# Two-layer graph network on one Trainium2 core: attention queries kept as three 16-bit parts, table and projection stages overlapped

## Chip, cores, metric

The kernel runs on one core of one Trainium2 chip, as one launch. The metric is the device time of one execution in microseconds. Before the change three runs took 6506.91, 6509.38 and 6517.25 us, so the median is 6509.38 us.

## The reference, cut to what matters

The graph has 6250 nodes with 256 features and 200,000 edges, sorted by destination node. The first layer is an attention with 8 heads of 32 features; the second is a relational layer with 16 relations. All arithmetic is in float32.

```python
h = jnp.maximum(_layernorm(x), 0.0)
Q = (h @ Wq).reshape(n, H, HD);  K = (h @ Wk)...;  V = (h @ Wv)...
score = einsum('ehd,ehd->eh', Q[dst], K[src]) / sqrt(HD)
score = score + relu(efeat @ W1 + b1) @ W2 + b2
m = segment_max(score, dst); ex = exp(score - m[dst]); denom = segment_sum(ex, dst)
out = segment_sum((ex / denom[dst])[:, :, None] * V[src], dst)
x = x + out.reshape(n, D) @ Wo + bo

h = jnp.maximum(_layernorm(x), 0.0)
all_msg = einsum('nf,rfo->rno', h, weight);  all_gate = einsum('nf,rf->rn', h, gate_weight)
msg = all_msg[rel_type, src] * norm * sigmoid(all_gate[rel_type, src])[:, None]
x = x + relu(segment_sum(msg, dst))
```

## The kernel before, in words

Nodes are cut into 49 blocks of 128, edges into 784 groups of 256 (two edges on each of 128 partitions). A *step* is one pair of a group and a block: since the edges are sorted by destination, 832 steps cover all pairs that meet. The work runs in five stages, one after the other with a barrier between them:

1. **Tables** (`edge_tables`): which group and which block each step has, the indices of its edges, and the penalties that keep the running maxima of different nodes apart. The sync engine loads the destinations, sources, types and weights of all edges; VectorE casts them and compares, TensorE turns them with one-hot matmuls, and all tables are stored to memory before the stage ends.
2. **Projections** (`node_projections`): seven batches of seven blocks. VectorE normalises a batch while TensorE works on the batch ahead of it; per block TensorE turns the normalised rows (`xT`, L654), and computes the queries (`qq`, L666) and the keys and values (`kv`, L668). ScalarE scales the queries into the tile `q` (L634) and puts keys and values into `kvo`, which goes to memory. The accumulator `att` is cleared by GpSimd (L552).
3. **Attention** (`attend`): 104 chunks of 8 steps. For each step GpSimd gathers the rows of keys and values of 256 edges (L919). ScalarE builds a one-hot matrix `pickT` of edges against nodes in two operations, `far_node` (`measure`, L956) and `pickT` (`pick`, L962), and TensorE multiplies it with the block's queries (`select`, L1055), so that each edge has its destination's query in `p_q`. VectorE multiplies that with the gathered keys (`dot`, L1144) and reduces (L1149). Eleven steps later it weighs the values (`weigh`, L1219), TensorE sums them by node with a second one-hot matrix (`add_up`, L1094), and VectorE adds the result to `att` (`add`, L1237). Between these steps TensorE runs a small network on the edge features of four steps at a time: `turn_ef` (L1028), `hidden` (L1035) and `mlp_out` (L1044), emptied by ScalarE (L934, L939, L946). Once a chunk, VectorE runs scans and a chain of small operations for the maxima (`scans`, `chain`, `drop`; L1157 to L1213) and rescales `att` (L1227).
4. **Messages** (`messages`), 49 blocks, and 5. **message sums** (`message_sums`), 784 groups.

Within a stage every engine runs its own list of instructions in the order in which the code writes it, and semaphores order the engines among each other. In attention TensorE's order in a step is: `select` of the next step, the part of the chunk's maxima that is due (`score`, `up`, `down`, `turn_drop`), the part of the edge network that is due, and `add_up` of the step twelve behind. The tile `dsts` holds the block-local destinations of four steps; the sync engine loads it in two halves, each behind a wait for `pickT` (L833).

A float32 matmul stands in the trace as two records, and so the four records of L1055 in a step are two matmuls of 128x256.

## Time and profile before

| What | Value |
|---|---|
| Median of three runs | 6509.38 us |
| The profiled execution | 6537.87 us, span 6536.0 us |
| TensorE busy | 4843.0 us (74%) |
| VectorE busy | 3434.5 us (53%) |
| ScalarE busy | 3313.2 us (51%) |
| GpSimd busy | 3269.9 us (50%) |
| Granted TensorE clock, mean | 0.854 |

The shares are means over five stages with different limits. They say which engines do much work, not which one a stage waits for; that is read from stretches inside a stage. Idle time of an engine that nobody waits for costs nothing. The matmul rows are partly modelled: a start is measured, an end is not.

### The profile page before, as it was taken

The numbers are of one execution on the slowest core, as the hardware profiler recorded it, in microseconds if no ns is written. First come the engines' busy times: TensorE is split into PE (matmuls) and PEld (weight loads), VectorE is DVE, ScalarE is ACT, GpSimd is POOL, SyncE is SP. The second block draws the span as 40 slices with busy tenths as digits, with TensorE's granted clock in tenths as the row PEclk, the third lists the DMA queues.
The fourth block names the chain that finished last, engine by engine and source line by source line (L and its number), as shares of the span: only waits on it lengthen the run. The fifth ranks groups of instructions, "written<-read, shape, count | busy, mean of one in ns | idle before, by whom it ended". The sixth has DMA issues, their size and how long they took to land. (4 is left out here: it accounts for less than half of the span.)

```text
span 6536.0 us, 106393 instructions
## 1 busy us (share of the span) xinstructions
PE 4843.0 (74%) x19812; PEld 2915.2 (45%) x19813; DVE 3434.5 (53%) x7946; ACT 3313.2 (51%) x8031; POOL 3269.9 (50%) x3311
## 2 busy tenths in 40 slices
PE   5889999999999999899799998444544445444545
PEld 3455555555555555555544444223333333333333
DVE  3278788888778878878833333222222222222224
ACT  1377777777777777777544443322223222222222
POOL 0155555555555555556500000666666666666565
PEclk8899999999999999999999999666666666666666
DMA  2467777776676767777644444322323233222223
GB/s 86 148 173 196 192 192 197 198 199 192 191 193 193 196 188 193 194 195 198 170 142 142 141 140 141 89 85 85 87 84 86 84 85 86 84 82 85 82 85 112
DMA packets 581918, 929.48 MB, mean 142 GB/s; under 512 B 116174, under 2 KB 418400, under 8 KB 581857
## 3 DMA queue, kind: packets, MB, share of 16 engines
q0 software_dynamic: 208384, 648.75, 35.5%
q1 hardware_dynamic: 373472, 280.04, 14.6%
q8 instruction: 23, 0.38, 0.0%
q14 instruction: 39, 0.31, 0.0%
HBM read 795.60 MB, written 132.88 MB: 142 GB/s over the span
## 5 line engine op out<-in xcount | busy, mean ns | idle before, releaser
L919 POOL DMA_INDIRECT kv_rows<-kv_d,idx x1664 | 1714.5, 1030 | 1265.7 <-PE sums L1094 690.5
L1677 PE MATMUL m_sums<-m_rows,m_oh 128*128 x3328 | 1182.8, 515 | 1271.2 <-issue 1003.6
L1614 POOL DMA_INDIRECT m_rows<-msg_d,m_idx x1568 | 1503.7, 959 | 958.7 <-issue 463.5
L1658 ACT ACTIVATE m_rows<-m_rows,m_norm 128x256 f32<-128x256 f32 x1568 | 710.7, 500 | 1737.2 <-DMA m_rows<-msg_d,m_idx 1617.6
L1677 PEld LDWEIGHTS m_sums<-m_rows,m_oh 128*128 128x128 f32 x3328 | 807.5, 258 | 1646.9 <-issue 1520.2
L1700 DVE TENSOR_TENSOR agg<-agg,m_sums 128x256 f32 x832 | 350.5, 421 | 1771.9 <-DMA kv_rows<-kv_d,idx 1025.2
L1094 PE MATMUL sums<-kv_rows,onehot 128*128 128x264 f32 x3328 | 960.3, 412 | 97.9 <-ACT onehot L976 63.3
L1055 PE MATMUL p_q<-q,pickT 128*128 x3328 | 903.3, 395 | 51.5 <-DVE prod L1144 22.7
L1094 PEld LDWEIGHTS sums<-kv_rows,onehot 128*128 128x128 f32 x3328 | 577.9, 193 | 510.1 <-issue 355.7
L939 ACT ACTIVATE hid<-p_hid,b1s 128x512 f32<-128x512 f32 x784 | 496.3, 684 | 555.2 <-PE p_hid L1035 319.5
L1055 PEld LDWEIGHTS p_q<-q,pickT 128*128 128x128 f32 x3328 | 631.4, 195 | 220.4 <-issue 129.1
L1547 PE MATMUL p_m<-wr,h1T 128*128 128x512 f32 x1568 | 710.9, 596 | 0.0
L1144 DVE TENSOR_TENSOR prod<-p_q,kv_rows 128x512 f32<-128x512 f32 x832 | 567.0, 682 | 76.4 <-DMA kv_rows<-kv_d,idx 34.8
L1219 DVE TENSOR_TENSOR kv_rows<-kv_rows,wgt 128x528 f32<-128x528 f32 x832 | 577.5, 694 | 36.9 <-issue 23.2
L1149 DVE TENSOR_REDUCE dots<-prod 128x16 f32<-128x512 f32 x832 | 571.0, 686 | 33.2
L969 ACT ACTIVATE far_dst<-t_iota,t_dst 128x128 f32<-128x128 f32 x1664 | 570.2, 393 | 0.4
L1237 DVE TENSOR_TENSOR att<-att,sums 128x264 f32 x832 | 352.7, 424 | 351.0 <-PE sums L1094 209.5
L1035 PE MATMUL p_hid<-efT,w1s 64*128 64x512 f32 x1568 | 452.8, 655 | 0.7 <-issue 0.7
L976 ACT ACTIVATE onehot<-far_dst,t_one 128x256 f32<-128x256 f32 x832 | 417.7, 502 | 68.4 <-PE sums L1094 49.0
L956 ACT ACTIVATE far_node<-dsts,t_node 128x256 f32<-128x256 bf16 x832 | 416.8, 501 | 12.8 <-DMA dsts<-dstrow_d 9.6
L962 ACT ACTIVATE pickT<-far_node,t_one 128x256 f32<-128x256 f32 x832 | 417.2, 501 | 0.1
L1388 POOL TENSOR_TENSOR x_res<-x_res,bos 128x256 f32<-128x256 f32 x49 | 35.6, 726 | 761.2 <-DMA x_res<-in_x_dram 724.2
(184 smaller groups left out, 4036.8 us busy)
## 6 DMA issues: line engine op xcount, KB each, us to landing
msg_d<-msg SPq DMA_DIRECT2D x196, 512.0 KB, 3.2
dsts<-dstrow_d SPq DMA_DIRECT2D x416, 128.0 KB
ef_raw<-in_edge_attr_dram SPq DMA_DIRECT2D x195, 256.0 KB
kv_rows<-kv_d,idx POOLq DMA_INDIRECT x1664
m_rows<-msg_d,m_idx POOLq DMA_INDIRECT x1568
kv_d<-kvo SPq DMA_DIRECT2D x49, 260.0 KB
pens<-pens_d SPq DMA_DIRECT2D x104, 96.2 KB
emlp<-mlp_d SPq DMA_DIRECT2D x104, 64.0 KB
```

The costliest lines, as they stand in the source:

```text
L919: pool.indirect_dma_start(rows[:, u, k, :], None, kv_d[:, :], bass.IndirectOffsetOnAxis(idx[:, half, c:c + 1], 0)).then_inc(gathered[u], 16)
L939: nc.scalar.activation(hid[:, k, :, :], p_hid[k][:, :].rearrange("p (g e) -> p g e", g=U), ACT.Relu, bias=b1s[:, half:half + 1]).then_inc( ...
L969: nc.scalar.activation(far_dst[:, k, :], t["iota"][:, :], ACT.Abs, scale=-1.0, bias=t["dst"][:, bass.ds(2 * s + k, 1)]).then_inc(fard_read ...
L1055: last = nc.tensor.matmul(p_q[u % 2][:, k * D:(k + 1) * D], pickT[:, u % PICKS, k * P:(k + 1) * P], q[:, bass.ds(b, 1), :], start=True, st ...
L1094: last = nc.tensor.matmul(sums[u % 2][:, 0:KV - D], onehot[:, u % HOTS2, k, :], rows[:, u % SLOTS, k, D:KV], start=(k == 0), stop=(k == 1))
L1144: nc.vector.tensor_tensor(prod[:, :, :], p_q[u % 2][:, :].rearrange("p (k d) -> p k d", k=2), rows[:, u, :, 0:D], ALU.mult).then_inc(prod_ ...
L1149: nc.vector.tensor_reduce(dots[:, x, :, u % R, :], prod[:, :, :].rearrange("p k (h c) -> p k h c", h=H), AX.X, ALU.add).then_inc(dots_done, 1)
L1219: nc.vector.tensor_tensor(v, v, wgt[:, x, :, u % R, :].unsqueeze(3).to_broadcast([P, 2, H, HD1]), ALU.mult).then_inc(weighed, 1)
L1547: last = nc.tensor.matmul(p_m[c % 4][:, :], hT[:, s, half, :], wr[:, half, 2 * c:2 * c + 2, :], start=(half == 0), stop=(half == 1))
L1614: pool.indirect_dma_start(rows[:, u, k, :], None, msg_d[:, :], bass.IndirectOffsetOnAxis(idx[:, u // HALF, c:c + 1], 0)).then_inc(gathered ...
L1658: last = nc.scalar.activation(rows[:, u, k, :], rows[:, u, k, :], ACT.Copy, scale=norm[:, bass.ds(2 * g + k, 1)])
L1677: last = nc.tensor.matmul(sums[u % BANKS][:, 0:D], onehot[:, u % HOTS, k, :], rows[:, bass.ds(slot, 1), k, :].rearrange("p a d -> p (a d)" ...
```

## The change

- **Queries in three parts.** `q` and `att` were two float32 tiles. They now share one tile `shelf` of bfloat16, with 50 slots of 768 numbers. The query of a block stands in it as three bfloat16 parts whose sum is the float32 value; the accumulator of block b lies in slot b and its query in slot b+1, so that sums overwrite a query that is no longer used. In the projections ScalarE writes the first part, and VectorE the remainder and the two other parts (`split`, `second`, `third`).
- **Select.** `far_node` and `pickT` are bfloat16, and `select` issues six bfloat16 matmuls (two halves, three parts each that add up in one bank of PSUM) in place of two float32 ones.
- **Add.** `att` isn't cleared. The addition becomes one operation that first multiplies the old value by `keep` of the step (0 at a block's first step, 1 otherwise).
- **Destination ring.** `dsts` holds two times four steps and is loaded by one transfer per four steps, behind a wait for steps that are four further back.
- **Tables.** VectorE starts when the destinations have landed, the other three arrays have their own waits, and casts are done in place. The loads of the first two batches of `x` and of the projection weights, and the normalising of the first batch, stand in this stage.
- **Penalties and lines.** The penalties are computed in the first iteration of the projections, one seventh at each block, and their stores and those of the lines stand in the projections too.
- **Next batch.** Its statistics and normalising start at blocks 0 and 4 of the batch ahead, and not at 1 and 5.

Stages 4 and 5 change only in the stride of `att`.

```diff
-            att = att_ctx.enter_context(nc.sbuf_tensor("att", [P, BLOCKS, H, HD1], F32, side="right"))
-            with nc.sbuf_tensor("q", [P, BLOCKS, D], F32) as q:
+            shelf = att_ctx.enter_context(nc.sbuf_tensor("shelf", [P, BLOCKS + 1, 3 * D], BF16, side="right"))
+            q = shelf[:, 1:BLOCKS + 1, :]
+            att = shelf[:, 0:BLOCKS, :].bitcast(F32)[:, :, 0:H * HD1]
...
-            sp.wait_ge(pads_set, 4)
-            for flat, to in ((dst, dst_i), (src, src_i), (edge_type, typ_i), (flat_w, nrm_f)):
...
+            load_edges(0, dst, dst_i, dst_in)
+            load_batch(sp, p, x, 0)
+            load_edges(1, src, src_i, src_in)
+            load_edges(2, edge_type, typ_i, typ_in)
+            load_edges(3, flat_w, nrm_f, nrm_in)
+            for i, m in enumerate((wq, wk, wv)):
+                sp.dma_start(p["w"][:, :, i * D:(i + 1) * D], m.rearrange("(c p) n -> p c n", p=P)).then_inc(p["w_in"], 16)
             sp.wait_ge(past_ready, 1)
...
+            load_batch(sp, p, x, 1)
+            sp.wait_ge(turned_taken, 4)
+            sp.dma_start(src_d, t_src[:, :]).then_inc(stored, 16)
+            sp.wait_ge(turned_taken, 8)
+            sp.dma_start(rel_d, t_rel[:, :]).then_inc(stored, 16)
+            sp.wait_ge(turned_taken, 12)
+            sp.dma_start(norm_d, t_norm[:, :]).then_inc(stored, 16)
+            full = TSTEPS // P
+            sp.wait_ge(turned_taken, len(jobs) - 4 + ST)
+            sp.dma_start(dstrow_d[0:full * P, :].rearrange("(c p) e -> p c e", p=P),
+                         dstrow[:, 0:full, :, :].rearrange("s c k p -> s c (k p)")).then_inc(p["stored"], 16)
+            sp.dma_start(dstrow_d[full * P:TSTEPS, :],
+                         dstrow[0:TSTEPS - full * P, full, :, :].rearrange("s k p -> s (k p)")).then_inc(p["stored"], 16)
+            sp.wait_ge(stored, 16 * 5)
...
-            pe.wait_ge(cast, 4)
-            pe.wait_ge(loaded, 16 * LOADS)
...
+            pe.wait_ge(dst_cast, 1)
...
+            dve.wait_ge(dst_in, 16 * 3)
-            nc.vector.scalar_tensor_tensor(out=rel_f[:, :, :], in0=typ_i[:, :, :], scalar=float(NPAD), in1=src_f[:, :, :],
-                                           op0=ALU.mult, op1=ALU.add).then_inc(cast, 1)
...
+            nc.vector.tensor_copy(dst_f, dst_i[:, :, :]).then_inc(dst_cast, 1)
+            dve.wait_ge(dst_cast, 1)
+            nc.vector.tensor_scalar(past[:, :], key[:, :], 1.0, None, ALU.add).then_inc(past_ready, 1)
+            nc.vector.tensor_scalar(step128[:, :], iota_s[:, :], float(P), None, ALU.mult)
+            nc.vector.tensor_copy(first_dst[:, :], dst_f[:, :, 0])
+            nc.vector.tensor_scalar(less_last[:, :], dst_f[:, :, GE - 1], -1.0, None, ALU.mult).then_inc(columns_ready, 1)
+            nc.vector.tensor_tensor(spread[:, :], dst_f[:, :, 0], dst_f[:, :, GE - 1], ALU.subtract).then_inc(columns_ready, 1)
+            dve.wait_ge(p["x_in"], 16 * X_LOADS)
+            for j in range(B):
+                nc.vector.bn_stats(p["stats"][:, j, :], p["xin"][:, j, :]).then_inc(p["stats_ready"], 1)
+            dve.wait_ge(p["stats_ready"], B)
+            for j in range(B):
+                nc.vector.bn_aggr(p["mv"][:, j, :], p["stats"][:, j, :]).then_inc(p["mv_ready"], 1)
...
+            nc.vector.memset(t["keep"][:, 0:1], 0.0)
+            nc.vector.tensor_tensor(t["keep"][:, 1:TSTEPS], nbase[:, 1:TSTEPS], nbase[:, 0:TSTEPS - 1], ALU.is_equal)
+            dve.wait_ge(p["std_ready"], 1)
+            nc.vector.reciprocal(p["rstd"][:, :, :], p["std"][:, :, :]).then_inc(p["rstd_ready"], 1)
+            dve.wait_ge(p["rstd_ready"], 1)
+            for j in range(B):
+                nc.vector.tensor_scalar(p["xn"][:, j, :], p["xin"][:, j, :], p["mv"][:, j, 0:1], p["rstd"][:, j, :],
+                                        ALU.subtract, ALU.mult).then_inc(p["xn_ready"], 1)
...
-            done(nc.vector.memset(pens[:, :, :], -BIG))
-            for st in range(ST):
-                rows = min(P, TSTEPS - st * P)
-                dve.wait_ge(drow_ready, st + 1)
...
             stores(0)
-            load(2)
+            load_batch(sp, p, x, 2)
+            full = TSTEPS // P
+            sp.wait_ge(pens_ready, ST)
+            sp.dma_start(pens_d[0:full * P, :].rearrange("(c p) e -> p c e", p=P), pens[:, 0:full, :]).then_inc(p["stored"], 16)
+            sp.dma_start(pens_d[full * P:TSTEPS, :], pens[0:TSTEPS - full * P, full, :]).then_inc(p["stored"], 16)
+            store_lines(0, H // 2)
+            sp.dma_start(line_d[:, :, 136:136 + R], lines[:, :, 9:9 + R]).then_inc(p["stored"], 16)
...
-            pool.memset(att[:, :, :, :], 0.0)
+            pool.memset(att[:, 0, :], 0.0)
...
+            def split(i, j):
+                n = B * i + j
+                first = isinstance(i, int) and i == 0
+                dve.wait_ge(q0_ready, n + 1)
+                nc.vector.scalar_tensor_tensor(out=qr[:, j, :], in0=qq[SLOT[j]][:, 0:D], scalar=HD ** -0.5, in1=q_part(0, n),
+                                               op0=ALU.mult, op1=ALU.subtract).then_inc(qr_ready, 1)
+                if not (first and j < 1):
+                    second(n - 1, (j - 1) % B)
+                if not (first and j < 2):
+                    third(n - 2, (j - 2) % B)
+            def second(n, j):
+                dve.wait_ge(qr_ready, n + 1)
+                nc.vector.tensor_copy(q_part(1, n), qr[:, j, :]).then_inc(q1_ready, 1)
+            def third(n, j):
+                dve.wait_ge(q1_ready, n + 1)
+                nc.vector.tensor_tensor(q_part(2, n), qr[:, j, :], q_part(1, n), ALU.subtract)
             def iteration(i, more):
                 for j in range(B):
+                    split(i, j)
+                    if isinstance(i, int) and i == 0:
+                        penalties(j)
...
+            def penalties(st):
+                rows = min(P, TSTEPS - st * P)
+                d = drow[0:rows, st, :]
+                if st >= 2:
+                    dve.wait_ge(pens_ready, st - 1)
+                nc.vector.tensor_tensor(differs[0:rows, st % 2, 1:GE], d[:, 1:GE], d[:, 0:GE - 1], ALU.not_equal).then_inc(differs_ready, 1)
+                nc.vector.tensor_scalar(pens[0:rows, st, 258:258 + GE], d, drow[0:rows, st, 0:1], -BIG, ALU.not_equal, ALU.mult)
+                nc.vector.tensor_scalar(pens[0:rows, st, 514:514 + GE], d, drow[0:rows, st, GE - 1:GE], -BIG, ALU.not_equal, ALU.mult)
+                dve.wait_ge(differs_ready, st + 1)
+                nc.vector.tensor_scalar(pens[0:rows, st, 1:GE], differs[0:rows, st % 2, 1:GE], -BIG, None, ALU.mult).then_inc(pens_ready, 1)
...
-                    nc.scalar.activation(q[:, bass.ds(n, 1), :].rearrange("p a d -> p (a d)"), qq[s][:, 0:D], ACT.Copy,
-                                         scale=HD ** -0.5)
+                    nc.scalar.activation(q[:, bass.ds(n, 1), 0:D].rearrange("p a d -> p (a d)"), qq[s][:, 0:D], ACT.Copy,
+                                         scale=HD ** -0.5).then_inc(q0_ready, 1)
...
+                    wait(pe, qr_ready, n + 1 - BACK[j])
...
-        dsts = sb("dsts", [P, U, 2 * P], BF16)
-        far_node = sb("far_node", [P, 2 * P])
-        pickT = sb("pickT", [P, PICKS, 2 * P])
+        dsts = sb("dsts", [P, 2, U, 2 * P], BF16)
+        far_node = sb("far_node", [P, 2 * P], BF16)
+        pickT = sb("pickT", [P, PICKS, 2 * P], BF16)
...
-            def load_dsts(i, pair):
-                if not first(i):
-                    sp.wait_ge(pick_ready, U * i + 2 * pair + 2 - U)
-                two = dstrow_d[bass.ds(U * i + 2 * pair, 2), :].rearrange("(a s) e -> a (s e)", a=1)
-                sp.dma_start(dsts[:, 2 * pair:2 * pair + 2, :].rearrange("p s e -> p (s e)"),
-                             two.to_broadcast([P, 4 * P])).then_inc(dsts_in[pair], 16)
+            def load_dsts(m, x):
+                if not (isinstance(m, int) and m < 2):
+                    sp.wait_ge(pick_ready, U * (m - 1))
+                four = dstrow_d[bass.ds(U * m, U), :].rearrange("(a s) e -> a (s e)", a=1)
+                sp.dma_start(dsts[:, x, :, :].rearrange("p s e -> p (s e)"), four.to_broadcast([P, 2 * P * U])).then_inc(dsts_in[x], 16)
 
...
-                        load_dsts(m + 1, 0)
-                        load_dsts(m + 1, 1)
+                        load_dsts(m + 1, (v + 1) % 2)
...
-                    last = nc.tensor.matmul(p_q[u % 2][:, k * D:(k + 1) * D], pickT[:, u % PICKS, k * P:(k + 1) * P],
-                                            q[:, bass.ds(b, 1), :], start=True, stop=True)
+                    for part in range(3):
+                        last = nc.tensor.matmul(p_q[u % 2][:, k * D:(k + 1) * D], pickT[:, u % PICKS, k * P:(k + 1) * P],
+                                                q[:, bass.ds(b, 1), part * D:(part + 1) * D].rearrange("p b d -> p (b d)"),
+                                                start=(part == 0), stop=(part == 2))
...
-                to = acc[:, bass.ds(b, 1), :]
-                nc.vector.tensor_tensor(to, to, sums[u % 2][:, 0:KV - D].unsqueeze(1), ALU.add).then_inc(added, 1)
+                to = att[:, bass.ds(b, 1), :].rearrange("p b e -> p (b e)")
+                nc.vector.scalar_tensor_tensor(out=to, in0=to, scalar=t["keep"][:, bass.ds(s, 1)], in1=sums[u % 2][:, 0:KV - D],
+                                               op0=ALU.mult, op1=ALU.add).then_inc(added, 1)
```

The first place is TensorE in the attention stage, the third step of four: `p_q` is the bank of the selected queries, `pickT` the one-hot matrix, `p_hid` and `p_mlp` belong to the edge network. Before:

```order
L693 TENSOR_LOAD t_steps
L1055 ISA
L1055 MATMUL p_q1<-q,pickT 128x256 x2
L1044 MATMUL p_mlp<-hid,w2s 32x256 x4
L1028 MATMUL p_hid0<-t_ident,ef_raw 128x128 x4
L693 TENSOR_LOAD t_steps
```

and now:

```order
L784 TENSOR_LOAD t_steps
L1143 ISA
L1143 MATMUL p_q1<-shelf,pickT 128x256
L1143 ISA
L1143 MATMUL p_q1<-shelf,pickT 128x256
L1143 ISA
L1143 MATMUL p_q1<-shelf,pickT 128x256 x4
L1131 MATMUL p_mlp<-hid,w2s 32x256 x4
L1115 MATMUL p_hid0<-t_ident,ef_raw 128x128 x4
L784 TENSOR_LOAD t_steps
```

Nothing but the select itself differs: six matmuls for two, and three register instructions for one.

The second place is VectorE at the start of the tables. Before:

```order
L367 CAST t_iota<-iota_i 128x128
L368 CAST t_node<-iota_g 128x1
L369 CAST dst_f<-dst_i 128x1792
L370 CAST src_f<-src_i 128x1792
L371 CAST iota_gf<-iota_g 128x7
L372 CAST iota_s<-iota_i 128x836
L373 TENSOR_SCALAR last_blk<-dst_i 128x7
L374 SCALAR_TENSOR_TENSOR rel_f<-typ_i,src_f 128x1792
```

and now (`xin`, `stats` and `mv` are the first batch of `x`, its statistics and its mean and variance):

```order
L428 TENSOR_SCALAR last_blk<-dst_i 128x7
L429 TENSOR_TENSOR key<-last_blk,iota_gf 128x7
L432 TENSOR_SCALAR passed<-iota_s,key 128x836 x6
L432 TENSOR_SCALAR passed<-iota_s,key 16x836
L434 CAST dst_i<-dst_i 128x1792
L436 TENSOR_SCALAR past<-key 128x7
L437 TENSOR_SCALAR step128<-iota_s 128x836
L438 COPY first_dst<-dst_i 128x7
L439 TENSOR_SCALAR less_last<-dst_i 128x7
L440 TENSOR_TENSOR spread<-dst_i 128x7
L443 BN_STATS stats<-xin 128x6 x7
L446 BN_AGGR mv<-stats 128x2 x7
```

The three long casts stand behind the comparisons (`passed`) that TensorE waits for, or later still.

## Rows read from the trace of the kernel before

**Rows 1.** The page: TensorE's busy tenths in 40 slices, and its granted clock.

```profile
PE   5889999999999999899799998444544445444545
PEclk8899999999999999999999999666666666666666
```

**Rows 2.** Stretches by stage: us, busy of PE, PEld, DVE, ACT, POOL, clock, DMA share, GB/s.

```profile
0.00:113.08 113.08, 53.47 (x236) 38.82 (x237) 43.16 (x94) 12.26 (x27) 3.05 (x16) 0.86 0.25 66
113.08:269.42 156.34, 139.52 (x490) 84.03 (x490) 41.64 (x154) 62.27 (x204) 12.45 (x2) 0.95 0.37 130
269.42:3265.00 2995.58, 2679.93 (x13560) 1607.94 (x13561) 2393.32 (x5179) 2177.55 (x5521) 1715.08 (x1676) 0.97 0.70 192
```

**Rows 3.** Groups of 1000 to 2500 us: count, busy us, mean ns, idle before.

```profile
L1055 PE MATMUL p_q<-q,pickT 128*128 x1680 | 450.3, 391 | 15.5 <-DVE prod L1144 9.4 <-ACT pickT L962 5.2 <-issue 0.6
L1055 PEld LDWEIGHTS p_q<-q,pickT 128*128 128x128 f32 x1680 | 316.9, 193 | 94.7 <-issue 48.7
...
L1237 DVE TENSOR_TENSOR att<-att,sums 128x264 f32 x420 | 178.2, 424 | 185.5 <-PE sums L1094 119.2 <-remote 58.6 <-issue 6.8
...
L1207 DVE SCALAR_TENSOR_TENSOR top<-pens,ends,top 64x256 f32<-64x256 bf16 x53 | 26.0, 491 | 1.9
...
L1213 DVE TENSOR_TENSOR fwd<-p_soft,top 64x256 f32<-64x256 f32 x53 | 22.1, 416 | 1.8
```

**Rows 4.** TensorE, in order of time: start, us, what.

```profile
2034.76 1.03 PE L1055 MATMUL p_q<-q,pickT 128*128 x4
2035.72 0.64 PE L1044 MATMUL p_mlp<-hid,w2s 128*32 128x256 f32 x8
```

**Rows 5.** VectorE in order of time, where the edge network has ended.

```profile
3219.22 0.41 DVE L1237 TENSOR_TENSOR att<-att,sums 128x264 f32 x1
...
3221.49 0.42 DVE L1237 TENSOR_TENSOR att<-att,sums 128x264 f32 x1
```

**Rows 6.** TensorE in the projections, one block.

```profile
134.03 1.03 PE L666 MATMUL qq<-w_qkv,hT 128*128 128x256 f32 x4
134.90 1.88 PE L668 MATMUL kv<-w_qkv,hT 128*128 128x512 f32 x4
...
136.83 1.03 PE L666 MATMUL qq<-w_qkv,hT 128*128 128x256 f32 x4
```

**Rows 7.** TensorE in the tables.

```profile
24.36 5.37 PE L290 MATMUL count<-passed,ones 128*128 128x418 bf16 x14 [24.36 <-DVE passed L385]
...
53.25 6.07 PE L306 MATMUL turned<-t_ident,rel_f 128*128 128x128 f32 x28
59.25 3.96 PE L306 MATMUL turned<-t_ident,nrm_f 128*128 128x128 f32 x28
```

**Rows 8.** Loads of weights for the count, and the granted clock of 25 to 26 us.

```profile
24.67 0.15 PEld L290 LDWEIGHTS count<-passed,ones 128*128 128x128 bf16 x1 [0.20 <-issue]
25.02 0.15 PEld L290 LDWEIGHTS count<-passed,ones 128*128 128x128 bf16 x1 [0.20 <-issue]
...
25.00:26.00 1.00, 1.00 (x4) 0.45 (x3) 0.00 (x0) 0.00 (x0) 0.00 (x0) 1.00 0.00 0
```

**Rows 9.** All engines in order of time, tables.

```profile
14.78 0.23 DVE L367 CAST t_iota<-iota_i 128x128 f32<-128x128 int32 x1 [14.66 <-DMA nrm_f<-in_edge_weight_dram]
...
20.20 4.02 DVE L385 TENSOR_SCALAR passed<-iota_s,key 128x836 bf16<-128x836 f32 x7
...
69.67 0.58 DVE L421 SCALAR_TENSOR_TENSOR goes_on<-joint,moved 1x418 f32<-1x418 f32 x1 [25.98 <-PE count L318]
...
81.15 0.37 ACT L352 ACTIVATE dstrow<-turned 68x256 bf16<-68x256 f32 x1
...
109.78 0.77 SPq L261 DMA_DIRECT2D line_d<-lines  x1
```

**Rows 10.** All engines in order of time, start of the projections.

```profile
113.08 1.64 POOL L551 MEMSET kvo<- 128x1848 f32 x1 [109.46 <-POOLq L117]
...
126.96 2.08 PE L666 MATMUL qq<-w_qkv,hT 128*128 128x256 f32 x4
```

262 lines of the change are left out of this document (136 added, 126 removed).

## The prediction, made before the changed kernel ran

> **What bounds the kernel now.** I read the page first. Its slices show five stages: a slow start, a long plateau in which TensorE is busy nine tenths and more at a granted clock of 0.9, and from the 26th slice on a part with the clock at 0.6 [rows 1]. Then I cut the span at the barriers. Tables take 113.08 us, projections 156.34, attention 2995.58 [rows 2]; the rest, 3271 us, is stages 4 and 5, in which the change touches a stride alone. I leave those at their time.
>
> Attention is 832 steps, so 2995.58 / 832 = 3.60 us a step. TensorE is busy 2679.93 us of it (89%), VectorE 2393.32 (80%), ScalarE 73%, GpSimd 57% and the DMA engines 70% [rows 2]. TensorE is what a step waits for most of the time: VectorE's `add` sat idle 185.5 us before 420 instances, 119.2 of them until TensorE's sums [rows 3]. But it is not alone. Where the edge network has ended and TensorE has little to do, two additions stand 3221.49 - 3219.22 = 2.27 us apart and VectorE has no gap between them [rows 5]: that is its own pace without the chunk's scans. With these its busy time is 2393.32 / 832 = 2.88 us a step. So TensorE can give up at most 3.60 - 2.88 = 0.72 us a step before VectorE's work alone fills it, and less in practice, since the two wait for each other.
>
> The tables are a chain: VectorE starts at 14.78, when the last of four arrays has landed, TensorE at 24.36, the last table leaves ScalarE at 81.15, and SP issues its last store at 109.78 [rows 7, 9]. The projections are TensorE's: 139.52 of 156.34 us busy, one block every 136.83 - 134.03 = 2.80 us, but the first product only at 126.96, which is 13.9 us after the stage begins at 113.08 [rows 2, 6, 10].
>
> **Select, the large term.** A float32 record of 256 columns takes (134.90 - 134.03) / 4 = 0.2175 us [rows 6]; the select's four records then hold the array for 0.87 us, and the next work stands 2035.72 - 2034.76 = 0.96 behind its start [rows 4], the rest being a start that stays. The new select has six bfloat16 records of 256 columns. The only bfloat16 matmuls of the trace are the 14 of the count: 25.02 - 24.67 = 0.35 us for 418 columns, 0.84 ns a column [rows 8], or 0.215 us for 256. That would be as long as the float32 record. The granted clock reads 1.00 there [rows 8], but I don't believe it: the two runs of 28 equal records of 128 columns at L306 took 6.07 and 3.96 us one behind the other [rows 7], so the first one still ran at the lower level (1.2 GHz), after a TensorE that had been idle until 24.36. There a float32 column costs 6.07 / 28 / 128 = 1.69 ns, twice the count's 0.84. So a bfloat16 column costs half a float32 record's at either level, and the new record 0.2175 / 2 = 0.109 us. Six make 0.65, which is 0.22 less than 0.87. Over 832 steps that is 180 us. The bounds are six records of 0.109 (180 us gained) and of 0.215 (1.29 us for 0.87, so 349 us lost). I take the first.
>
> Three register instructions for one stand on TensorE's sequencer. They run while the array works on the matmuls ahead; I cost them at nothing, and if the cover fails at 0.05 us each they cost up to 0.1 us a step.
>
> **What is late next in attention.** TensorE's busy time falls to 2680 - 180 = 2500 us. VectorE's `add` becomes an operation with a scalar: such a one of 256 elements takes 491 ns against 416 for the plain one [rows 3], so 0.07 us more a step, 2.95 in all. At 3.60 - 0.22 = 3.38 us a step VectorE is then 87% busy. TensorE waits 316 us in the stage today (2996 - 2680), and it will wait more often for a VectorE or a ScalarE that is 7 points fuller. I choose 0.04 us a step for that, 33 us in all; the ends are nothing and the whole 180. What remains is 147 us.
>
> The longer destination ring frees SP from a wait behind `pickT` and halves the number of these transfers. ScalarE's `far_node` hardly ever waits for them, so I count nothing, as I do for bfloat16 `far_node` and `pickT`, whose elements are as many as before. Clearing `att` ran on GpSimd beside the first loads; nobody waited for it.
>
> **Tables.** The destinations are the first of four arrays of equal size, and the fourth landed at 14.78, so I put the first at 8, with 6 and 12 as ends. From VectorE's start to `passed` lie 20.20 - 14.78 = 5.4 us [rows 9], mostly casts that now stand behind; 0.5 stays. `passed` itself takes 4.02. TensorE so starts at 12.5 in place of 24.36, 12 us earlier. From there to the last table it runs as before, and the last ScalarE write comes at 69.5 for 81.5. The new work of VectorE here (statistics and normalising of a batch, `keep`, some 9 us) fits into the 25.98 us for which it waits before `goes_on` [rows 9]. The penalties, their stores and those of the lines, which filled 81.5 to 110.5, are gone, and the stores that stay awaited are the early ones. The stage ends near 71 for 113.08: 42 us, with 30 and 47 as ends.
>
> **Projections.** The first batch is normalised, its weights have landed, and only GpSimd's fill of 1.64 us [rows 10] and the first turn stand ahead of the first product: 2.4 us for 13.9, so 11.5 us gained. After that the stage stays TensorE's at 2.80 us a block. VectorE gets three operations for each of 49 blocks (about 1.2 us by rows of that width, 0.4 us each [rows 3]) and the penalties, at 1.2 us in each of the first seven. It is busy 41.64 us of 156.34 today [rows 2], and 115 us after, over some 145. In the first batch 1.2 + 1.2 us and its share of the next batch come to 3.1 us a block against 2.80, so the first batch may lose 2 us; the earlier normalising of the next batch gives back about as much at six seams. SP's line stores stand between stores of `kvo`, whose ring is seven blocks, 19.6 us. I count zero, from 6 us lost to 3 gained.
>
> **Sum.** 147 + 42 + 11.5 = 200 us. The profiled execution took 6537.87 us, of which 1.87 lie around the span; it becomes 6338. It was 28.5 us over the median of 6509.38, and by the same distance I predict 6310.
>
> **Rivals.**
> - *VectorE takes over.* For it speaks that it is busy 80% now and has 2.95 us of work in a step to come. If it kept all of its waits (602 us, 0.72 a step) the step would be 3.67 and nothing would be gained in attention; most of these are waits for TensorE [rows 3], so they shrink. I price this case at a third of the 180: 60 + 53 gained, 6396.
> - *TensorE's waits shrink too.* A third of its 316 us of waits goes as ScalarE, with smaller outputs and an SP that doesn't stand behind it, keeps ahead: 180 + 105 gained in attention, 6171. Against it: ScalarE has the same instructions, and its durations follow element counts.
> - *The bfloat16 record is as slow as the count's reads.* This ends on the other side: 6 x 0.215 = 1.29 for 0.87, 0.42 x 832 = 349 us lost, less 53 of the first stages: 6805. It decides from a record of (0.87 + 53 / 832) / 6 = 0.156 us on. Against it stand the two rates of L306.
> - *Loads of weights show.* Each record has its own load, 0.15 us for bfloat16 [rows 8], longer than the new matmul of 0.109. If it were not hidden, the select would cost 6 x 0.259 = 1.55 us, 0.68 more, and the kernel 566 - 53 = 513 us more: 7022. Against it: the float32 records stand 0.2175 apart although each has a load of 193 ns [rows 3, 6], so these loads overlap matmuls that fill the same rows of the array. The Trainium skill, "TensorE: Matmul & The Clock Gate", Part 3 (The mechanism), says that a load overlaps running matmuls only where the row groups differ, which is this rival; the trace speaks against it.
> - *The overlap in the first stages fails*, by a wait on the first batch that holds VectorE up: 40 us less, 6350. It lies inside the first case's range.
>
> **How the numbers follow.** The forecast has 0.70, the last of the rivals included, with a range of its own of 6265 to 6360. VectorE taking over has 0.16, the larger gain 0.08, the slow record 0.04, loads that show 0.01, and 0.01 is left for an attention that doesn't move while the first stages do not either. The range is 6225 to 6400: it takes in the takeover's price and the near part of the larger gain. About 0.2%, 13 us, is what a measurement of this kernel can tell from no change. Faster has 0.94, within 0.2% 0.01, slower 0.05.
>
> **What would show it.** In the changed profile the tables' barrier should stand near 71 us and the first product near 73; attention should be some 150 us shorter, its step 3.42 us; the select's records 0.109 us apart; VectorE at 86% or 87% in attention; stages 4 and 5 at 3271 us. A record pitch over 0.15 would make the forecast wrong outright. A right pitch with a stage of over 2900 us would show that VectorE or ScalarE has taken what TensorE gave.

## The result, and the profile after

The changed kernel takes 6485.16 us (median of 10 runs, 6457.60 to 6496.84) where the kernel before, timed beside it, takes 6515.98. The ratio is 0.9949, with a 95% interval of 0.9932 to 0.9965: about 31 us faster. A repetition (e5) gave 0.9953 (0.9935 to 0.9971). The forecast was 6310, some 200 us faster, and its range ended at 6400. The direction was right, and most of the gain did not come.

The page of the changed kernel, as in [rows 1]: TensorE's busy tenths, VectorE's, the granted clock, and three groups of section 5.

```profile
span 6477.2 us, 110596 instructions
PE   8788888888888888888799998445444445444445
DVE  6488888888888888888833333222222222222224
PEclk9899999999999999999899999666666666667666
L1143 PE MATMUL p_q<-shelf,pickT 128*128 x4992 | 718.4, 281 | 70.3 <-DVE prod L1233 33.6
L1143 PEld LDWEIGHTS p_q<-shelf,pickT 128*128 128x128 bf16 x4992 | 476.8, 100 | 333.8 <-issue 191.2
L1326 DVE SCALAR_TENSOR_TENSOR shelf<-shelf,t_keep,sums 128x264 f32 x832 | 402.4, 484 | 344.9 <-remote 215.4
```

Against [rows 1] TensorE's nines of the attention have become eights. The stretches by stage show where that went (columns as in [rows 2]): tables, projections, attention, the rest.

```profile
0.00:63.40 63.40, 44.47 (x236) 31.27 (x237) 41.39 (x89) 12.62 (x28) 7.58 (x17) 0.93 0.42 136
63.40:207.50 144.10, 140.15 (x490) 84.10 (x490) 84.95 (x307) 60.44 (x202) 1.90 (x2) 0.98 0.38 132
207.50:3237.00 3029.50, 2576.66 (x15264) 1476.41 (x15264) 2442.59 (x5203) 2182.19 (x5545) 1726.09 (x1676) 0.95 0.67 190
3237.00:6477.20 3240.20, 1952.42 (x5486) 1177.39 (x5486) 945.90 (x2496) 1051.51 (x2255) 1534.83 (x1617) 0.74 0.33 101
```

The last cut of [rows 2] stood at 3265, 16 us too early. These are the kernel before's two stretches with the cut behind its last addition:

```profile
269.42:3281.00 3011.58, 2692.39 (x13600) 1615.96 (x13600) 2404.56 (x5203) 2186.58 (x5545) 1715.08 (x1676) 0.97 0.69 191
3281.00:6536.00 3255.00, 1957.60 (x5486) 1176.40 (x5486) 945.10 (x2496) 1052.07 (x2255) 1539.32 (x1617) 0.74 0.34 101
```

The tables take 49.7 us less and the projections 12.2 less. Attention takes 17.9 us more, although TensorE is busy 115.7 us less in it: its waits have grown from 319 us (3011.58 - 2692.39) to 453. The clock column falls from 0.97 to 0.95.

The select itself came out as forecast. This is TensorE in order of time, and it is the counterpart of [rows 4]:

```profile
2011.43 0.82 PE L1143 MATMUL p_q<-shelf,pickT 128*128 x6
2012.18 0.64 PE L1131 MATMUL p_mlp<-hid,w2s 128*32 128x256 f32 x8
```

The next work stands 0.75 us behind the select's start, where it stood 0.96 behind it before, so the six records hold TensorE 0.21 us less a step. The question for the runs is why 832 such steps don't show.

### The profile page after: what moved, and what is told of

Read it like the earlier page. It is cut to its first block and busy times, and to the rows that moved or that the text cites. A ratio compares the mean times of both kernels' runs of the same rounds, so it can differ in the third digit from the quotient of the medians.

```text
span 6477.2 us, 110596 instructions
## 1 busy us (share of the span) xinstructions
PE 4713.7 (73%) x21476; PEld 2769.2 (43%) x21477; DVE 3514.8 (54%) x8094; ACT 3306.8 (51%) x8030; POOL 3270.4 (50%) x3312
## 5 line engine op out<-in xcount | busy, mean ns | idle before, releaser
L1183 PE MATMUL sums<-kv_rows,onehot 128*128 128x264 f32 x3328 | 976.1, 418 | 144.2 <-ACT onehot L1063 79.9
L1143 PE MATMUL p_q<-shelf,pickT 128*128 x4992 | 718.4, 281 | 70.3 <-DVE prod L1233 33.6
L1143 PEld LDWEIGHTS p_q<-shelf,pickT 128*128 128x128 bf16 x4992 | 476.8, 100 | 333.8 <-issue 191.2
L1326 DVE SCALAR_TENSOR_TENSOR shelf<-shelf,t_keep,sums 128x264 f32 x832 | 402.4, 484 | 344.9 <-remote 215.4
L1122 PE MATMUL p_hid<-efT,w1s 64*128 64x512 f32 x1568 | 466.2, 673 | 0.8 <-issue 0.8
L1043 ACT ACTIVATE far_node<-dsts,t_node 128x256 bf16<-128x256 bf16 x832 | 416.5, 501 | 12.6 <-DMA dsts<-dstrow_d 8.2
L1525 DVE TENSOR_SCALAR msg<-p_m,gate 128x256 f32<-128x256 f32 x392 | 171.8, 480 | 457.2 <-PE p_m L1637 454.6
```

The lines of the kernel that those rows point to most:

```text
L1143: last = nc.tensor.matmul(p_q[u % 2][:, k * D:(k + 1) * D], pickT[:, u % PICKS, k * P:(k + 1) * P], q[:, bass.ds(b, 1), part * D:(part + 1 ...
L1183: last = nc.tensor.matmul(sums[u % 2][:, 0:KV - D], onehot[:, u % HOTS2, k, :], rows[:, u % SLOTS, k, D:KV], start=(k == 0), stop=(k == 1))
```

## The experiments

Each run stands against the kernel before on its own chip, in five rounds. That kernel's median lay between 6392 and 6504 us from chip to chip, so between chips only ratios are compared. The changed kernel itself ran again on e5's chip alone: where another run is called faster or slower than it, its ratio is set against 0.9953 from there, or 0.9949 from the first comparison. 0.001 is 6.5 us. A *chunk* below is eight steps. Its length is worked out from the trace, as the distance from one `prod` to the eighth behind it, over 88 chunks in the middle of the attention. The time at the low clock is added up from the clock's entries in the trace, from 350 to 3150 us. It is 201 us in the changed kernel's first trace and 116 in that of the kernel before, where the expectations name 213 and 123.

**The addition, and TensorE's load.** The first four share a chip. e1 puts the plain addition into the changed kernel, e4 puts an operation with a factor into the kernel before. e2 and e3 change the number of parts in the select.

```diff
 e1  -scalar_tensor_tensor(out=to, in0=to, scalar=t["keep"][:, s], in1=sums, op0=mult, op1=add)
     +tensor_tensor(to, to, sums, add)
 e2  -for part in range(3):   +for part in range(1):
 e3  -for part in range(3):   +for part in (0, 1, 2, 0):
 e4  (kernel before)
     -tensor_tensor(to, to, sums, add)
     +scalar_tensor_tensor(out=to, in0=to, scalar=t["one"][:, 0:1], in1=sums, op0=mult, op1=add)
```

> The changed kernel with VectorE's old form of the addition to att (two operands, no factor from keep); the clearing of a row at the first step of a block is left out, and the divisor in the next stage is held at 1 or more so that its numbers stay finite. Measured so far: the changed kernel stands at 0.9949 of the kernel before, 31 us faster, where 200 were forecast. Theory A (the addition is on the path): the new form takes 484 ns for 424, 60 ns x 832 = 50 us, so this run should be 35 to 50 us faster than the changed kernel, ratio near 0.988. Theory B (TensorE's saved time is eaten by a lower clock) and theory C (TensorE's semaphores come late, and the waits on them don't shrink with the select): VectorE idles 5 us in each chunk of 28.7, the 60 ns lie in that slack, and at most 15 us are gained, ratio 0.993 to 0.996.

Measured: 0.9970 (0.9954 to 0.9986). The plain addition shows no gain in the changed kernel, so theory A falls for it. The changed kernel did not run on this chip, but e11 below says the same of the float32 form.

> The changed kernel with one of the three parts of a query multiplied in the select (two records a step for six; the rest of the query is left out). It takes another 0.44 us a step, 363 us in all, from TensorE. If TensorE's array set the pace, the kernel would be some 300 us faster, ratio 0.95. Theory B: the clock is granted at the lower level more often still, over 300 us of the attention for 213, and the time stays within 40 us of the changed kernel. Theory C (loop between TensorE, VectorE and ScalarE with late semaphores, no array that is full): 30 to 100 us faster, with the low stretches about as many as in the changed kernel.

Measured: 0.9915 (0.9897 to 0.9933), 22 us faster than the changed kernel where 363 us of array time are gone, and 35 us faster than e1 on the same chip. The clock was low for 441 us, against 201 and 225 in the two traces of the changed kernel and 150 in e1.

```profile
350.00:3150.00 2800.00, 2201.60 (x11498) 1168.74 (x11498) 2362.53 (x5048) 2096.11 (x5354) 1669.93 (x1596) 0.92 0.70 197
```

```profile
PE p_mlp L1131 <- ACT hid L1026: 238.9, 104, 3.6
PE p_soft L1174 <- DVE fwd L1302: 97.8, 88, 2.6
```

The first fence is the stretch from 350 to 3150 us in the columns of [rows 2], the second has TensorE's longest waits in it (us, times, longest). TensorE now stands 598 us of 2800, above all before `p_mlp`, for ScalarE's `hid`. So TensorE's array doesn't set the pace here.

> The changed kernel with a fourth part in the select (the first once more, so the sums are other numbers): eight records of 0.109 us, which hold TensorE 0.87 us a step, as long as the four float32 ones did before. Forecast's picture (the array sets the pace): 180 us slower than the changed kernel, ratio 1.022. Theory B (a fuller TensorE keeps its clock): low stretches fall back from 213 us towards 123 us, and the time is the same or up to 30 us better than the changed kernel's. Theory C: 10 to 50 us slower, ratio 0.997 to 1.003.

Measured: 1.0115 (1.0094 to 1.0135), 105 us slower than the changed kernel and 93 slower than e1, with the clock low for only 85 us. Theory B expected no loss, theory C up to 50 us. More work on TensorE costs, then, while less gains nearly nothing. What of the 105 us is array time and what the register work of two more matmuls is taken up with e18.

> The kernel before with VectorE's addition to att made an operation with a factor (1.0 from a column), as in the changed kernel, and nothing else. Theory A: 30 to 50 us slower than the kernel before, ratio 1.005 to 1.008. If the 60 ns lie in VectorE's slack: under 15 us, ratio up to 1.002.

Measured: 1.0050 (1.0035 to 1.0065), 32 us slower. In the kernel before, the addition's 60 ns were on the path. In the changed one (e1) no such cost showed.

**Parts of the change alone.** The next four share a chip. e6 keeps everything but the select, e7 only the first two stages, and e8 puts a wait into TensorE's program.

```diff
 e6  -activation(q[:, n, 0:D], qq, Copy)             +activation(q[:, n, 0:2 * D].bitcast(F32), qq, Copy)
     -pickT BF16; for part in range(3): matmul(p_q half, pickT half, q[:, b, part])
     +pickT F32;  matmul(p_q half, pickT half, q[:, b, 0:2 * D].bitcast(F32))
 e7  as e6, and: q and att in tiles of their own, plain addition, dsts in two halves,
     pool.memset(att), no splitting of q in the projections
 e8   last.then_inc(summed, 1)
     +pe.wait_ge(summed, s + 1)
```

> The changed kernel itself, once more, so that the runs beside it stand against it on one chip. Its ratio to the kernel before was 0.9949 (0.9932 to 0.9965); every theory expects that again.

Measured: 0.9953 (0.9935 to 0.9971).

> The changed kernel with its select as before: the queries stay float32 in the shelf (in the place of the first two parts), pickT is float32, two records of each column half become one, four float32 records of the array a step for six bfloat16 ones. All else, the addition with keep among it, is the changed kernel's. The forecast put 180 us on this edit, ratio 1.02. Eight bfloat16 records cost 1.0166 times the changed kernel (if that repeats), although they hold the array as long as the float32 ones. Theory C (the waits follow the number of times TensorE stands or is late, the select's 0.22 us a step are worth a third at most): 20 to 60 us slower than the changed kernel, ratio 0.998 to 1.004. Theory D (a bfloat16 record costs more beside its array time than a float32 one, by its own weight load and its three address computations): no difference or faster than the changed kernel, ratio 0.990 to 0.996, since the first two stages give 61 us and the addition takes 32.

Measured: 0.9855 (0.9832 to 0.9878), 64 us faster than the changed kernel beside it. Taking the bfloat16 select away is a gain. Theory D had the sign. These are the stretches 350 to 3150 of e5 and e6, in the columns of [rows 2]:

```profile
350.00:3150.00 2800.00, 2422.48 (x14370) 1380.60 (x14371) 2280.68 (x4857) 2051.57 (x5211) 1606.65 (x1555) 0.96 0.67 192
```

```profile
350.00:3150.00 2800.00, 2566.20 (x13044) 1530.82 (x13040) 2350.42 (x4998) 2092.66 (x5324) 1651.53 (x1600) 0.98 0.69 197
```

In the same 2800 us e6 gets through 4998 operations of VectorE, e5 through 4857. Its TensorE waits 234 us and e5's 378, and its clock was low for 92 us against 225.

> The changed kernel's first two stages with the attention of the kernel before: float32 queries in a tile of their own, float32 select, plain addition, att cleared by GpSimd ahead, destinations in two halves; the splitting of the queries in VectorE is gone from the projections. What is left is the overlapped tables and projections. Their gain in the two traces is 61 us (first row of attention at 218 for 279 us). If the stages add up, 55 to 65 us faster than the kernel before, ratio 0.990 to 0.992, and 25 to 35 us faster than the changed kernel. If a gain in the first stages doesn't reach the end of the kernel: ratio 0.995 or more.

Measured: 0.9913 (0.9891 to 0.9935), 57 us faster than the kernel before. The traces have 61.9 us less in these stages (49.7 + 12.2), so within its interval the first stages' gain arrives whole at the end of the kernel.

> The changed kernel in which TensorE, behind its sums of each step, waits for its own semaphore of these sums before its next work. The order of the instructions stays. In the trace the updates of TensorE's semaphores come up to 3 us after the modelled ends while its records follow each other without a gap (median 0.7 us for sums), and 14 ns after them where it pauses. Theory C (the updates are held until TensorE's stream pauses): the wait makes a pause of 0.2 to 0.3 us a step, up to 250 us of TensorE's time, but VectorE's additions and ScalarE's one-hot no longer stand behind late sums; the idle time before add falls from 3.5 us a chunk to under 2, and the kernel changes by less than 100 us either way, most likely 50 us slower to 50 faster. If the delays are an error of the record times and the sums really end that late, VectorE's waits stay as long and the kernel is 200 us or more slower.

Measured: 1.0424 (1.0400 to 1.0449), 306 us slower than the changed kernel. The delay of the updates for `sums` went to 14 ns, but this is TensorE in order of time:

```profile
2004.86 1.06 PE L1183 MATMUL sums<-kv_rows,onehot 128*128 128x264 f32 x4
2006.75 0.87 PE L1143 MATMUL p_q<-shelf,pickT 128*128 x6 [0.83 <-ACT pickT L1049]
```

Each step now has a pause of 0.83 us, where 0.2 to 0.3 were expected. The wait also holds the sequencer, and the select's register work, a load of 0.30 us and the address computations, runs in the pause in place of beside the sums. So the run doesn't decide between the readings of the late updates. It does show how much the sequencer does under cover. And in it the clock was never low, although TensorE was busy only 2183 of 2800 us, less than in e2:

```profile
350.00:3150.00 2800.00, 2182.88 (x13161) 1174.75 (x13162) 2084.09 (x4382) 1878.94 (x4733) 1497.97 (x1404) 1.00 0.62 174
```

**The ring.** e6 beat e7 by 38 us although its addition is the longer one. Of what differs, the ring was the suspect. These four share a chip. e9 is e6 without VectorE's splitting operations. e10 is e6 with the old ring and e11 is e6 with the plain addition, and both keep the splitting operations. e12 is the changed kernel with the old ring.

```diff
 e9   -split: scalar_tensor_tensor(qr, ...); tensor_copy(q part 1, ...); tensor_tensor(q part 2, ...)
 e10, e12
      -dsts [P, 2, U, 2 * P]; load_dsts(m + 1, (v + 1) % 2): four steps, 256 KB
      +dsts [P, U, 2 * P];    load_dsts(m + 1, 0); load_dsts(m + 1, 1): two steps, 128 KB each
 e11  the diff of e1, in e6
```

> The run e6 (changed kernel with the float32 select) without VectorE's three operations a block that split the queries in the projections, which e6 still made for nothing. It is the version for use: the changed kernel's overlapped first stages, shelf, addition with keep and longer destination ring, with float32 queries and select. The projections are TensorE's at 2.80 us a block, so the operations were hidden: the same as e6 within 10 us, ratio 0.984 to 0.988, and faster than both kernels.

Measured: 0.9839 (0.9821 to 0.9857).

> The run e6 with the destinations loaded in two halves of a ring of four steps, as in the kernel before. e6 was 34 us faster than e7, which differs from it in this ring, in the plain addition (which should favour e7 by up to 32) and in where q and att lie. Theory R (the longer ring gives the gain: SP no longer stands behind pickT and its other loads go out earlier): 30 to 65 us slower than e6, ratio 0.990 to 0.996. Forecast (the ring counts nothing): as e6, ratio 0.984 to 0.988.

Measured: 0.9902 (0.9885 to 0.9919), 41 us slower than e9, which also lacks the splitting operations, and 31 us slower than e6 by the ratios. In the traces 3 us of it lie ahead of the attention (the first select starts at 215.60 us, in e9 at 212.60).

> The run e6 with VectorE's plain addition (clearing left out, divisor in the next stage held at 1 or more). Theory A (60 ns x 832 = 50 us of VectorE's time lie on the path, as 32 us did in e4): 25 to 45 us faster than e6, ratio 0.979 to 0.982. If they lie in slack, as e1 suggests for the bfloat16 select (0.997 on its chip against 0.995 for the changed kernel): ratio 0.984 to 0.988.

Measured: 0.9862 (0.9843 to 0.9882). The plain addition shows no gain here either.

> The changed kernel with the destinations loaded in two halves as before, all else its own. Theory R: 30 to 65 us slower than the changed kernel, ratio 1.000 to 1.005, which would put what the bfloat16 select does alone on the slow side of the kernel before. If the ring counts nothing here: 0.994 to 0.996.

Measured: 1.0040 (1.0025 to 1.0056), 57 us slower than the changed kernel. Without the longer ring the change as a whole would have been a loss. e12 and e10 share the chip and differ in the select alone: with the old ring the bfloat16 form is 90 us slower than the float32 one, where e5 and e6 have 64. SP's longest waits from 350 to 3150 us (us, times, longest), first with the old ring (e10), then with the new (e9):

```profile
SPq L924 <- ACT pickT L1053: 677.0, 118, 11.1
SPq L941 <- PE p_hid L1119: 454.5, 125, 7.9
```

```profile
SPq L930 <- PE p_hid L1106: 892.7, 101, 12.9
SPq L914 <- ACT pickT L1040: 5.4, 4, 1.8
```

With the old ring SP stands 677 us behind `pickT` with the other loads queued behind it. With the new one it stands before the edge features' load instead, which is to say that it is ahead. The new ring also has fewer packets (300177 for 327314 in this stretch). No run separates the two.

**What the select loses.** e13 to e16 share a chip, and e18 ran later. A fixed block takes the load of the block's number and all address computations of the select from the sequencer. The queries used are then those of the last block, so these runs compute other sums. In e16 the first column half's matmul is made twice. One such matmul shows as two float32 records, so e16 has six records for four and puts 0.435 us a step into TensorE, 362 us in all. The text below says 0.22 and 180, which is half of it.

```diff
 e13, e14  -b = block_of(nc, pe, t, s)         ... q[:, bass.ds(b, 1), ...]
           +                                   ... q[:, BLOCKS - 1, ...]
 e15       -start=(part == 0), stop=(part == 2)    +start=True, stop=True
 e16       +for part in range(2 - k):              (around the float32 matmul of e9)
 e18       e3 with the fixed block of e13
```

> The changed kernel whose select reads the queries of one fixed block in every step, so that TensorE's sequencer has neither the load of the block's number nor three address computations a step; the records stay six. Theory S (the sequencer's work for six records with computed addresses is what the bfloat16 select loses): 60 us or more faster than the changed kernel, ratio 0.986 or less, and level with e14. Theory E (the shorter select turns into waits of TensorE for VectorE and ScalarE, and these lower the clock): within 20 us of the changed kernel, ratio 0.992 to 0.998.

Measured: 0.9911 (0.9881 to 0.9940), some 27 us faster than the changed kernel, and 33 us faster than e15, which keeps the register work and shares the chip.

> The run e9 (float32 select) with the same fixed block. Both theories expect it within 15 us of e9, ratio 0.982 to 0.986, as one load and one address computation a step were hidden behind the matmuls.

Measured: 0.9839 (0.9811 to 0.9866), the same as e9. The float32 select's register work was hidden, the bfloat16 select's was not. But without it e13 is still 47 us behind e14.

> The changed kernel in which each of the three parts starts its own sum in PSUM, so that only the third part is left in p_q (the summing of the parts is left out); the records and all waits stay. If adding onto PSUM costs a bfloat16 record time: 30 us or more faster. Theories S and E: as the changed kernel, 0.993 to 0.997.

Measured: 0.9962 (0.9943 to 0.9981). It stands as the changed kernel does, so adding onto PSUM has no cost that shows.

> The run e9 with five in place of four... namely one float32 record of the select repeated in the first column half (three records a step for two), so that the select holds TensorE 0.22 us a step longer; the numbers stay. If the array set the pace: 180 us slower than e9, ratio 1.012. Theory E (TensorE has waits in which the records fit): 0.22 us a step come back by a half at most, 30 to 90 us slower, ratio 0.989 to 0.998, with fewer low stretches of the clock than e9.

Measured: 1.0017 (1.0000 to 1.0035), 116 us slower than e9 for 362 us of array time. This is where TensorE is full (columns of [rows 2]):

```profile
350.00:3150.00 2800.00, 2726.84 (x14291) 1776.91 (x14288) 2263.40 (x4805) 2041.05 (x5172) 1659.13 (x1539) 1.00 0.67 190
```

It waits 73 us of 2800. In e9 it waits 247:

```profile
350.00:3150.00 2800.00, 2552.72 (x13018) 1525.03 (x13018) 2347.67 (x4998) 2088.09 (x5315) 1652.79 (x1594) 0.99 0.69 196
```

About two thirds of the added work doesn't show in the time. Most of that went into waits that were there before, and the clock was low for 10 us in place of 72.

> The run e3 (eight bfloat16 records of 0.109 us in the select, the array time of the four float32 ones) with the fixed block of e13, so that the sequencer has no load and no address computations for them. e3 stood at 1.0115 and e14, the float32 select with a fixed block, at 0.9839, though both hold the array 0.87 us a step and the low stretches of the clock were as few. Theory S (the four address computations a step are what the bfloat16 form loses there): near e14, ratio 0.984 to 0.992. If something of the bfloat16 records themselves costs time (their number, their weight loads, late updates of TensorE's semaphores): 1.004 to 1.011.

Measured: 0.9961 (0.9945 to 0.9977), between the two. Of the 180 us between e3 and the float32 form, the sequencer's work is 100 by the ratios, which come from three chips. The clock was low for 109 us (e14: 48).

**The edge network's loop.** e17 moves TensorE's sums ahead of `p_mlp` and `p_hid` in the steps that have them.

```diff
 for u in range(SLOTS): select(s + 1); score / up / down / turn_drop
+    if u % U in (1, 2): add_up(s - LATE - 1)
     mlp_out, hidden, turn_ef
-    add_up(s - LATE - 1)
+    if u % U not in (1, 2): add_up(s - LATE - 1)
```

> The run e9 with TensorE's sums of a step put ahead of the edge network's products (p_mlp and p_hid) in the two steps of four in which these wait for ScalarE's hid. Theory E: TensorE's waits (2.25 us a chunk in e9, 0.57 of them before p_mlp) are waits for ScalarE's and VectorE's results; with sums in the gap the wait before p_mlp falls and VectorE gets its sums earlier: 10 to 60 us faster than e9, ratio 0.975 to 0.982. If the edge network's own loop (p_hid, hid, p_mlp) is what decides, putting it later costs: ratio 0.986 or more.

Measured: 1.0988 (1.0964 to 1.1011), a tenth slower. TensorE's longest wait:

```profile
PE sums L1172 <- ACT onehot L1054: 442.4, 165, 4.5
```

The sums need ScalarE's `onehot`, which stands behind `hid` in ScalarE's order. `hid` waits for `p_hid`, which now stands behind the sums. So a wait that looks fillable was one link of a loop over TensorE and ScalarE. The clock was low for 560 us in this run, so a part of its loss, which no run separates, is the clock's.

**What the clock took.** Chunks with no low stretch against all chunks, worked out from each trace (us a chunk; the last column is the difference of means x 104 chunks):

| run | all chunks | chunks at full clock | us at the low clock | cost, us |
|---|---|---|---|---|
| before | 28.61 | 28.24 | 116 | 38 |
| changed | 28.76 | 28.11 | 201 | 68 |
| e5 changed again | 28.96 | 28.14 | 225 | 86 |
| e6 float32 select | 28.16 | 27.79 | 92 | 38 |
| e12 changed, old ring | 29.30 | 28.30 | 251 | 104 |
| e10 float32, old ring | 28.50 | 28.25 | 79 | 26 |
| e13 changed, fixed block | 28.20 | 27.47 | 184 | 76 |
| e14 float32, fixed block | 27.97 | 27.84 | 48 | 13 |

Chunks with long waits are also those in which the clock falls, so the column's cost is an upper reading. Each row is one execution, and rows are to be compared in the pairs that share a chip: the first two, e5 with e6, e12 with e10, e13 with e14. Of the last pair the profiled executions lie 12 us apart and the medians 43. The slopes of chunk length over low time (0.36 to 0.51 us a us in these eight traces) bear its size out. A low stretch looks like this in the changed kernel, TensorE in order of time:

```profile
2024.65 2.08 PE L1122 MATMUL p_hid<-efT,w1s 64*128 64x512 f32 x4
2026.66 1.73 PE L1183 MATMUL sums<-kv_rows,onehot 128*128 128x264 f32 x4
```

And this is the stretch that holds it, behind the one before it, in the columns of [rows 2]:

```profile
2020.00:2024.00 4.00, 2.43 (x14) 1.42 (x14) 3.10 (x7) 3.02 (x9) 2.17 (x2) 1.00 0.90 220
2024.00:2028.00 4.00, 4.00 (x10) 1.79 (x10) 3.04 (x5) 1.22 (x3) 2.19 (x3) 0.57 0.81 236
```

The granted clock reads 0.57, mostly its lower level of 1.2 GHz. The four `p_hid` take 2.08 us here and 1.13 at the full clock. In the 4 us before, TensorE was busy 2.43. The Trainium skill, "TensorE: Matmul & The Clock Gate", Part 1, on how oscillation bites in real kernels, counts half of the throttled time as lost. The slopes agree with that or lie a little under it.

## Why the prediction was wrong, step by step

- **Tables.** The last table left ScalarE at 61.09 and the stage ended at 63.40, forecast 69.5 and 71. The gain was 49.7 us for 42, just outside the 30 to 47 given. TensorE started at 13.29, forecast 12.5. The step that missed is "From there to the last table it runs as before": this took 48.2 us, and 57.2 in the kernel before. The 36 records that turn the sources show why, first before, then now:

```profile
42.99 10.34 PE L301 MATMUL turned<-pick,src_f 128*128 128x176 f32 x36
```

```profile
29.78 5.60 PE L355 MATMUL turned<-pick,src_i 128*128 128x176 f32 x36
```

By their pace that is the lower level of the clock against the full one, which the changed kernel was granted earlier in its stage (0.62 from 21.2 to 29.7 us, 1.00 from 29.8 to 35.3; before, the trace reads 1.00 there too, against the pace, as in [rows 8]). The forecast had nothing for it, so 8 of the 9 us were luck.
- **Projections.** The first product stood 65.51 - 63.40 = 2.1 us behind the barrier, forecast 2.4. Blocks still follow 2.80 us apart (the first products of two blocks at 69.93 and 72.73). The gain was 12.2 for 11.5. VectorE's new work was hidden, and it is busy 84.95 us, where 115 were reckoned. With the tables, e7 puts the gain at 57 us for 53.5.
- **The record's length.** 0.109 us was right, and loads of weights (100 ns) didn't show. These two rivals fell.
- **The select, this is the step that failed.** "Over 832 steps that is 180 us", less "0.04 us a step", 33 in all, for new waits. The prediction's own ends for these waits were nothing and the whole 180. They were the whole 180 and more: against the float32 select in the same kernel and on the same chip (e6) the bfloat16 one is 64 us slower, and 90 with the old ring (e12, e10). The term should have been +64 and stood at -147. The runs divide it so:
  - In the float32 form 362 us more of array work cost 116 (e16), as TensorE had waits for it. In the bfloat16 form 363 us less gained 22 (e2). The step is set by loops over TensorE, ScalarE and VectorE (e2's and e17's waits). The busy share of 89% in [rows 2] looked like a bound and was not one.
  - With longer waits the clock was low more often: 225 us for 92. e2, with the longest waits, has 441, and e16, with hardly any, 10. By the table that is up to 48 us of the 64 (86 - 38), and up to 63 between e13 and e14. The prediction had [rows 1] before it, with a clock of 0.9 in the attention, and never asked what a less busy TensorE does to it.
  - The register work, put at nothing with up to 0.1 us a step if the cover failed: it failed in part, 27 to 33 us or 0.03 to 0.04 a step (e13). With a fourth part it is 100 (e3 against e18).
  - At full clock and with no register work the shorter select does gain in the one trace of each, 27.84 - 27.47 = 0.37 us a chunk or 38 us (e14, e13), a fifth of the 180. These three terms make up to 48 + 33 - 38 = 43 of the 64 us, and the rest is not assigned.
- **The addition.** "+0.07 us a step, hidden": 60 ns, and no cost showed in the changed kernel (e1, e11). In the kernel before it would have cost 32 us (e4). The time of an operation of an engine that is 80% busy can be on the path or off it, depending on what the neighbours do.
- **The ring, the second miss.** "I count nothing", since `far_node` hardly waits. It gave 31 to 41 us (e10 against e6 and e9) and 57 (e12). The prediction looked at who waits for the destinations, and not at what is queued behind them on SP.
- **Stages 4 and 5.** 3240.2 us; set against the same cut of before, 3255.0. Forecast as unchanged. The 15 us are no effect of the shelf that a run shows: behind the last addition e4, without the shelf, has 3193 us, and e1 to e3 on the same chip, with it, 3189 to 3195. The traces of e5 and e7 on one chip, with and without it, differ by 15 us the other way about (3221 with, 3237 without), as single executions may.
- **The rivals.** "VectorE takes over" came nearest in size, 6396, but VectorE is busy 2442.59 of 3029.50 us, 81% and not 86 or 87. No single engine took over. An attention that doesn't move at all had 0.01, and only together with first stages that fail.

Put together from pairs of runs: first stages -57, from e7 to e10 (addition, shelf, the splitting operations kept) -7, from there to e9 (ring, splitting operations gone) -41, bfloat16 select +64 is -41 us; measured were -31 and -33. Each term is known to 15 to 20 us.

Two more things stay open. Eight bfloat16 records without register work (e18) are 79 us slower than four float32 records (e14) that hold the array as long, and the clock's cost by the same reckoning (67 against 13) covers 54 of them. And why chunks with the changed kernel's register work are longer at full clock by more than the time shows isn't settled: e15, beside e13 on its chip, has 27.98 against 27.47, which is 53 us over the stage for 33 in the time. A fuller chunk also keeps its clock more often.

**The version to use** is e9: the overlapped first stages and the longer ring of the change, with float32 queries and select. It stands at 0.9839 of the kernel before, about 105 us faster, and 0.9839 / 0.9953 = 0.989 of the changed one.

## What to carry to other kernels

An engine at 89% is a bound only if its waits vanish when work is added to it: adding array work (e16) or taking more away (e2) tells in one run what the busy share can't. Where TensorE shares its steps with other engines in loops, work saved on it turns into waits, and with these the clock can be low more often, and more be lost than was saved. For a load that is moved or merged, look at what stands behind it on its queue, not only at who reads it.

## What the runs showed of the hardware

- TensorE's updates of semaphores come late in most of these traces, and those of the other engines don't. From 1000 to 2500 us ScalarE's and VectorE's come 8 to 13 ns after the ends of their operations, while half of those for `sums` in the repetition of the changed kernel come over 0.5 us after the modelled end, and a tenth over 2.4 us. Here, in its first trace, VectorE waits until 2013.9 for sums that started at 2010.44 and whose modelled end is at 2011.6:

```profile
2010.44 1.16 PE L1183 MATMUL sums<-kv_rows,onehot 128*128 128x264 f32 x4
```

```profile
2013.93 0.49 DVE L1326 SCALAR_TENSOR_TENSOR shelf<-shelf,t_keep,sums 128x264 f32 x1 [1.37 <-remote]
```

The sum of such delays over TensorE's recorded updates in that stretch was 855 us in the repetition, 655 in e9 and 427 in e16. For `sums` alone the median is 14 ns in e8 and 13 in e17, whose TensorE pauses much, but only 28 ns in e16, where it hardly pauses. So neither a pausing nor a full stream accounts for them, and what holds them was not found.
- The clock doesn't follow the busy share alone. With a pause of some 0.8 us in each step (e8) TensorE was busy 78% of the stretch and never at the low level. With waits of up to 3.6 us for ScalarE (e2) it was busy 79% and at the low level for 441 us.
